# Layer-1 attention: score tiles in pairs, both masks of a pair in a row, and another order of a head

## What was changed

The mask matmuls move. A tile of an even step gets no mask in its own turn; the following odd step multiplies its own mask and, right behind it, that of the even tile, whose scores are only then announced (`a_s`) as complete. The lists of the three engines get another order. The number of matmuls, their sizes and the buffers stay.

```diff
-                if n1 == keys:
+                if i % 2:
 
                     nc.tensor.matmul(o[:, n1 - n0 - P:n1 - n0], IDB[:, :], MASKB[:, :], start=False, stop=False)
-                last = nc.tensor.matmul(o, QL[:, p, tile(tt)], KH[:, p, n0:n1], start=False, stop=True)
-            last.then_inc(sem("a_s"), 1)
+                    nc.tensor.matmul(s_view(i - 1)[:, -P:], IDB[:, :], MASKB[:, :], start=False, stop=True)\
+                        .then_inc(sem("a_s"), 1)
+                last = nc.tensor.matmul(o, QL[:, p, tile(tt)], KH[:, p, n0:n1], start=False, stop=bool(i % 2) or n1 < keys)
+            if i % 2:
+                last.then_inc(sem("a_s"), 1)
```

More of the change, by code:

```diff
@@ L869, in pe_head_1 @@
             if not early:
-                a_transpose(pe, g, 5)
+                a_values(pe, g, q, 2)
             a_scores(pe, h, p, 1)
             if not early:
-                a_values(pe, g, q, 2)
-                a_values(pe, g, q, 3)
-                a_values(pe, g, q, 4)
+                a_transpose(pe, g, 5)
                 a_transpose(pe, g, 6)
@@ L878, in pe_head_1 @@
             if not early:
+                a_values(pe, g, q, 3)
                 a_transpose(pe, g, 7)
+                a_transpose(pe, g, 8)
+                a_values(pe, g, q, 4)
             a_scores(pe, h, p, 3)
-            if not early:
-                a_transpose(pe, g, 8)
             a_scores(pe, h, p, 4)
@@ L886, in pe_head_1 @@
                 a_values(pe, g, q, 6)
-                a_values(pe, g, q, 7)
                 a_transpose(pe, g, 9)
@@ L890, in pe_head_1 @@
             a_scores(pe, h, p, 5)
+            if not early:
+                a_values(pe, g, q, 7)
             a_transpose(pe, h, 1)
+            a_transpose(pe, h, 2)
             if not early:
@@ L895, in pe_head_1 @@
             a_scores(pe, h, p, 6)
-            a_transpose(pe, h, 2)
+            a_transpose(pe, h, 3)
+            a_transpose(pe, h, 4)
             a_scores(pe, h, p, 7)
@@ L900, in pe_head_1 @@
                 pe.wait_ge(sem("kv_lo"), 1)
-            a_transpose(pe, h, 3)
             a_values(pe, h, p, 0)
             a_values(pe, h, p, 1)
-            a_transpose(pe, h, 4)
         def pe_drain(pe, h, p):
@@ L988, in act_head_1 @@
             g, q = h - 1, 1 - p
-            if not early:
-                a_turned_hi(act, g, q, 4)
-                a_exp(act, g, q, 7)
             if not final:
@@ L995, in act_head_1 @@
                 a_turned_hi(act, g, q, 5)
+                a_turned_hi(act, g, q, 6)
             a_exp(act, h, p, 0)
+            if not early:
+                a_turned_hi(act, g, q, 7)
             a_exp(act, h, p, 1)
             if not early:
-                a_turned_hi(act, g, q, 6)
                 a_out(act, g, q, 0)
-                a_turned_hi(act, g, q, 7)
+                a_turned_hi(act, g, q, 8)
             a_exp(act, h, p, 2)
-            if not early:
-                a_turned_hi(act, g, q, 8)
             a_exp(act, h, p, 3)
@@ L1007, in act_head_1 @@
                 a_turned_hi(act, g, q, 9)
-            a_exp(act, h, p, 4)
             a_turned_hi(act, h, p, 0)
             a_turned_hi(act, h, p, 1)
+            a_turned_hi(act, h, p, 2)
+            a_exp(act, h, p, 4)
             a_exp(act, h, p, 5)
@@ L1015, in act_head_1, with act_drain @@
                 a_out(act, g, q, 1)
-            a_turned_hi(act, h, p, 2)
+            a_turned_hi(act, h, p, 3)
             a_exp(act, h, p, 6)
-            a_turned_hi(act, h, p, 3)
-        def act_drain(act, h, p):
             a_turned_hi(act, h, p, 4)
             a_exp(act, h, p, 7)
+        def act_drain(act, h, p):
             a_turned_hi(act, h, p, 5)
@@ L1056, in dve_head_1 @@
             g, q = h - 1, 1 - p
-            if not early:
-                a_turned_lo(dve, g, q, 4)
             a_max(dve, h, p, 0)
@@ L1061, in dve_head_1 @@
                 a_turned_lo(dve, g, q, 5)
+                a_turned_lo(dve, g, q, 6)
             a_max(dve, h, p, 1)
             if not early:
-                a_weights(dve, g, q)
-                a_turned_lo(dve, g, q, 6)
+                a_turned_lo(dve, g, q, 7)
             a_max(dve, h, p, 2)
-            if not early:
-                a_turned_lo(dve, g, q, 7)
             a_max(dve, h, p, 3)
@@ L1071, in dve_head_1 @@
                 a_turned_lo(dve, g, q, 8)
+                a_turned_lo(dve, g, q, 9)
+                a_weights(dve, g, q)
+            a_turned_lo(dve, h, p, 0)
             a_max(dve, h, p, 4)
-            if not early:
-                a_turned_lo(dve, g, q, 9)
+            a_turned_lo(dve, h, p, 1)
             a_max(dve, h, p, 5)
-            a_turned_lo(dve, h, p, 0)
-            a_turned_lo(dve, h, p, 1)
+            a_turned_lo(dve, h, p, 2)
             a_max(dve, h, p, 6)
-            a_turned_lo(dve, h, p, 2)
             a_max(dve, h, p, 7)
             a_turned_lo(dve, h, p, 3)
+            a_turned_lo(dve, h, p, 4)
         def dve_drain(dve, h, p):
-            a_turned_lo(dve, h, p, 4)
             a_turned_lo(dve, h, p, 5)
```

## What the kernel has to compute

```python
scores = jnp.einsum('bthd,bshd->bhts', q, k) * scale
causal = jnp.tril(jnp.ones((t, t), dtype=bool))
scores = jnp.where(causal[None, None], scores, jnp.finfo(scores.dtype).min)
probs = jax.nn.softmax(scores, axis=-1)
out = jnp.einsum('bhts,bshd->bthd', probs, v).reshape(b, t, H * D)
return out @ wo
```

## Baseline

| what | value |
|---|---|
| time, median of 3 runs | 815.11 us (814.31 to 815.15) |
| time of the profiled execution | 814.32 us |
| its span | 812.5 us |
| PE busy | 730.2 us (90%) |
| DVE busy | 586.4 us (72%) |
| ACT busy | 549.2 us (68%) |
| POOL busy | 431.9 us (53%) |
| chain that ended last, PE | 70% |
| the same, DVE / ACT | 12% / 10% |

### One profiled run, no edit

The page is one execution under the profiler, slowest core; times in us unless marked ns, Lnnn a source line. Parts: engine busy times, 40 slices in busy tenths (PEclk is TensorE's granted clock), DMA queues, the critical chain, the costliest instruction groups (busy, mean ns, idle before and its releaser), DMA issues.

```text
span 812.5 us, 16101 instructions
## 1 busy us (share of the span) xinstructions
PE 730.2 (90%) x4856; PEld 607.5 (75%) x4856; DVE 586.4 (72%) x1050; ACT 549.2 (68%) x1114; POOL 431.9 (53%) x469
## 2 busy tenths in 40 slices
PE   2926999999789999999889599999999999999898
PEld 1614666666658899988678488888888888889687
DVE  5497788788659877883689677777777777767663
ACT  4445999999335666643536788888888888872450
POOL 5154666666243343420469647777677767745310
PEclk9966999999989999999999899999999999999999
DMA  4055663231069000000000000000000000003001
GB/s 142 1 237 203 181 196 64 52 66 38 1 190 238 1 0 0 0 1 1 1 0 1 1 14 14 15 26 13 13 13 26 13 13 13 26 15 117 1 1 52
DMA packets 41736, 40.68 MB, mean 50 GB/s; under 512 B 33312, under 2 KB 36128, under 8 KB 41248
## 3 DMA queue, kind: packets, MB, share of 16 engines
q1 hardware_dynamic: 41696, 40.18, 16.8%
HBM read 23.33 MB, written 9.50 MB: 40 GB/s over the span
## 4 chain that ended last, share of the span: by engine, by line
PE 70%; DVE 12%; ACT 10%; issue 4%; POOL 2%; DMA 1%; ACTq 0%; DVEq 0%; SPq 0%; POOLq 0%
PE PS L153 9%; PE PS L846 8%; PE PS L154 8%; PE PS L155 8%; PE PS L826 5%; PE PS L863 5%; PE PS L821 4%; PE PS L862 4%; PE PS L822 4%; ACT AT L362 4%; ACT AH L361 2%; PE PS L311 2%; PE PS L572 2%; PE PS L312 2%; DVE AL L387 2%
## 5 line engine op out<-in xcount | busy, mean ns | idle before, releaser
L1052 DVE TENSOR_TENSOR PTL<-PS,PTH 128x512 fp32r<-128x512 f32 (+1 forms) x160 | 101.4, 637 | 52.6 <-ACT PTH L975 52.1
L1040 DVE TENSOR_REDUCE NM<-PS 128x1 f32<-128x1024 f32 (+7 forms) x128 | 96.3, 753 | 25.4 <-PE PS L826 25.4
L975 ACT CAST PTH<-PS 128x512 fp32r<-128x512 f32 (+1 forms) x160 | 86.6, 543 | 30.6 <-PE PS L846 27.5
L968 ACT ACTIVATE PB<-PS,NM 128x1024 f32<-128x1024 f32 (+7 forms) x128 | 95.3, 746 | 10.1 <-DVE NM L1040 9.7
L362 ACT ACTIVATE AT<-PS 128x512 f32<-128x512 f32 (+1 forms) x160 | 86.2, 592 | 12.7 <-PE PS L274 12.7
L846 PE MATMUL PS<-IDF,PB 128*128 128x128 f32 x576 | 88.1, 276 | 1.3 <-DVE PTL L1052 1.2
L821 PE MATMUL PS<-KH,QH 128*128 128x512 f32 (+1 forms) x192 | 75.4, 393 | 8.1 <-DVE KL L1764 6.9
L862 PE MATMUL PS<-PTH,KVS 128*128 128x256 f32 x320 | 78.8, 282 | 0.0
L826 PE MATMUL PS<-KH,QL 128*128 128x512 f32 (+1 forms) x192 | 75.9, 396 | 0.0
L863 PE MATMUL PS<-PTL,KVS 128*128 128x256 f32 x320 | 75.7, 281 | 0.0
L846 PEld LDWEIGHTS PS<-IDF,PB 128*128 128x128 f32 x576 | 64.8, 140 | 7.6 <-issue 5.6
(11 more groups left out here) (298 smaller groups left out, 2155.1 us busy)
## 6 DMA issues: line engine op xcount, KB each, us to landing
l_stacks<-SLT SPq DMA_DIRECT2D x16, 512.0 KB, 3.8
LB<-l_rows SPq DMA_DIRECT2D x16, 256.0 KB, 3.4
WO<-in_wo SPq DMA_DIRECT2D x1, 3072.0 KB, 28.2
UP<-in_up SPq DMA_DIRECT2D x4, 640.0 KB, 5.0
DOWN<-in_down SPq DMA_DIRECT2D x4, 640.0 KB, 6.5
WQN<-in_wqn SPq DMA_DIRECT2D x1, 1536.0 KB, 6.6
WV<-in_wv SPq DMA_DIRECT2D x1, 1536.0 KB, 14.6
GU<-in_gu SPq DMA_DIRECT2D x1, 1536.0 KB, 6.7
```

The lines of the kernel that those rows point to most:

```text
L968: nc.scalar.activation(p_view(i), s_view(i), ACT.Exp, bias=stat(NM, p, i), accum_out=stat(LS, p, i))\
L975: nc.scalar.copy(PTH[:, n % 5, 0:w], PS[:, PT_BANKS[n % 2], 0:w]).then_inc(sem("a_ph"), 1)
L1040: nc.vector.tensor_reduce(stat(NM, p, i), s_view(i), axis=AX.X, op=ALU.max, negate=True).then_inc(sem("a_m"), 1)
L1052: nc.vector.tensor_tensor(PTL[:, slot, 0:w], PS[:, PT_BANKS[n % 2], 0:w], f(PTH[:, slot, 0:w]), ALU.subtract)\
```

## Forecast, written ahead of the run

The prediction took TensorE to set the pace in the attention stage. Mask saving 3.8 us plus 4 us of removed waits minus 3 us of new ones, put at about 4.5 us, gave 810.8 us, range 806.5 to 815.5.

## Timing with the edit

Change in run time: +1.2%.

The changed kernel takes 826.44 us (median of 4 runs, 825.38 to 827.32) against 815.13 us: a ratio of 1.0124, 95% interval 1.0107 to 1.014, so about 11 us slower. The profiled execution took 826.88 us, its span is 825.0 us.

The account below looks back on a forecast made before the run.

Parts of the forecast that it names:

- That TensorE sets the pace and each of its waits adds to the time: Attention stage of layer 1: TensorE, busy 31.98 of 32 us, sets the pace; saved matmul time comes off, added waits count.
- The price of a mask and what a second one behind it costs: Mask matmuls: one costs 0.12 us, a second right behind about 0.06; pairing saves 0.06 us per pair, 3.8 over 64.
- That grouping transposes saves nothing by itself: TensorE's transposes: moving them together gains nothing, since each short matmul exposes the load of its successor wherever it stands.
- The two waits of the old order go: TensorE's waits, 0.15 us before second transposes and 0.25 before next head's scores, shrink: perhaps 0.25 a head, 4 over 16.
- The new waits come to 0.2 us a head, 3 us in all: The 128-key score tile waits for an exponential behind the copy of group 7: about 0.2 us a head, 3 us lost.
- 3.8 + 4 - 3: The forecast's sum in us: mask saving 3.8, old waits removed 4, new waits 3 given back; stated as about 4.5.
- The strongest way to a slower time: Second score tile waits for the previous head's last exponential (shared bank): 0.5 us in each of 16 heads, about 819 us.

## Afterwards

### Why the prediction was wrong

A head makes eight score tiles (the scores of 128 queries each). VectorE takes their maxima, ScalarE their exponentials; TensorE transposes these in ten groups (0 to 9), ScalarE copies and VectorE subtracts what was transposed, and TensorE multiplies each group with the values (value group 0 to 9). ScalarE's output copies then free the bank that the next value groups write.

The main cause: in the new order TensorE stands still for ScalarE, with a smaller share of waits for VectorE. Waits on TensorE rose from 0.54 us to 2.32 us in a pair of heads, 0.9 us a head; the saving at the masks is 0.06 us a pair, four pairs a head. The difference is about 0.65 us, and the profile shows 0.57 us in each of heads 1 to 14, 8 of the 12.5 us between the two profiled executions. The new order without paired masks, timed alone, was slower by a ratio of 1.0168, more than the whole change (1.0124). And ScalarE is what holds it: with the second exponential moved ahead of a copy a head of the new order took 16.84 us, and with ScalarE's four output copies cut to 16 of 512 columns as well it took 16.26, while the same cut in the old order left a head at 16.34 us.

Point by point:

- *That TensorE sets the pace and each of its waits adds to the time* was right: the terms as measured, 0.24 us a head saved at the masks, 0.27 us of old waits gone and 1.16 us of new ones, give 0.65 us a head, and 0.57 was measured.
- *The price of a mask and what a second one behind it costs* was right: one mask costs 0.12 us, two in a row 0.18 us. What reached the end was less. The new order took 830.76 us with separate masks and 826.44 us with paired ones, 4.3 us for 3.8 forecast, but that agreement is in part luck: heads 1 to 14 took 17.04 and 16.91 us, 0.13 instead of 0.24 us a head, since the waits are about 0.1 us a head longer with paired masks, ahead of the transposes of groups 0 and 4 above all; in the profiled executions the rest lies outside these heads, 1.7 us of it ahead of the first one, where the pairing does nothing. The Trainium skill's page "TensorE: Matmul & The Clock Gate" gives, in its section on LDWEIGHTS, a load time in ns of the column count over 1.2, from which 107 ns for 128 columns is an estimate. The distance between starts fits it, since each further 128-column transpose in a row adds 0.11 us (four take 0.36 to 0.38 us, seven 0.71 us). The records of the loads themselves do not: they take 0.14 us for the transposes, 0.19 for scores and values and 0.10 for the masks, so that the load sets the distance is not shown.
- *That grouping transposes saves nothing by itself* was not tested alone, but the distances between starts fit it: three take 0.25 us and seven 0.71, and the matmul behind a run of them takes 0.08 us more, whatever the length of the run.
- *The two waits of the old order go* was right: neither 0.15 us ahead of the second group of transposes nor 0.25 us ahead of every other head's scores is left in the changed kernel.
- *The new waits come to 0.2 us a head, 3 us in all*: this step of the sum failed. The one wait that was foreseen, the 128-key score tile behind the second exponential, is 0.41 to 0.48 us. It was sized with four transposes at 0.60 us, the length of their record, where 0.36 to 0.38 us lie between the starts, and with the exponential at 0.46 us, which with the read of its sum behind it takes 0.57. Three waits were not seen: the value group 0 behind the output copies, 0.31 to 0.44 us, the transposes of group 4 behind VectorE, 0.22 us, and those of group 0, 0.12 us. In all 1.06 to 1.26 us a head, 16 us over heads 1 to 14. (The terms as stated, 3.8 + 4 - 3, also add up to 4.8 and not 4.5 us, which changes nothing.)
- The reason why they were not seen is that ScalarE was taken to have room, by its 27.89 busy us of 32. It has room as a mean, and the new order puts it where nothing waits. In the changed kernel ScalarE idles 1.15 us a head until the transposes of groups 1 and 2 are there, since its list has their copies ahead of the exponentials of the fifth and sixth score tile, and since VectorE's list has the fifth tile's maximum behind the subtraction of group 0, so that it ends only at 625.82 us; then two copies, two exponentials and two output copies run one behind the other, 3.8 us (625.38 to 629.18), while TensorE wants the output bank after 3.65 us (its matmul begins in effect at 629.34, 0.31 us of it a wait). In the old order the fifth tile's maximum and exponential ran ahead of the copies and subtractions of groups 0 and 1.
- Waits were also counted one by one, and they are links of one chain. With the second exponential moved ahead of the copy of group 7 the wait ahead of the score tile vanished, and the kernel took 826.43 us, the same: the wait came back, 0.25 us ahead of the transposes of group 0 and 0.15 us ahead of value group 5, since the output copies and the third exponential follow on ScalarE anyway. Only the wait ahead of value group 0 could be taken away alone: with that group and the next moved behind the next head's first scores a head took 0.36 us less.
- *The strongest way to a slower time*, the second score tile behind the last exponential of the head before, did not happen: the changed trace has no wait there. The outcome was slower by another way.
- The two ends were left out of the sum. The first head, which has no work of an earlier head to fill in, took 16.10 instead of 14.02 us: TensorE waits 1.62 us (before 1.14) for the second exponential and 1.10 us for the third. The last head took 1.14 us longer; there another copy of 0.93 us stands ahead of the output copies, as in the old order, and in the new one value group 0 waits 0.88 us for it.

The late announcement of the wide tiles, the other cause that was tested, is not what made the changed kernel slower, but the pairing is no free change. In the old order the paired masks alone made the kernel 4.2% slower (850.28 us): a head took 2.12 us more, and 1.47 us of it is a wait of the second transposes for a subtraction behind the late maximum.

Open: how much of the 0.22 us wait for VectorE could be taken away, and whether an order exists that keeps the 0.06 us a pair of masks without the waits; neither was tried. Nor was anything tried at the two ends: with ScalarE's copies cut, heads 1 to 14 were 0.08 us shorter than in the old order, yet the kernel took 820.1 us against 815.2 before, its first head 16.18 us against 14.02. The best order timed here that writes the whole output, with two value groups moved behind the next head's first scores, still took 823.97 us.

### What to carry to other kernels

An engine with 13% idle time may still decide: ask of a new order not how busy each engine is, but where in the period its idle time lies and what it must run without a gap between two demands of the engine that sets the pace. The Trainium skill's page "Perfetto Trace Analysis" (section "Optimization Strategy") tells to look for the gaps on the engine one optimizes and the semaphore behind each; in the changed trace that reading leads straight to ScalarE (0.19 us idle ahead of the score tile, released by an exponential), but in the trace before there were hardly gaps to read (31.98 of 32 us busy), and there it is the slack of each hand-over that has to be read. A wait that is taken away at one place of a chain can return at the next, as one of the two tried here did, so count chains, not waits; and a batch that saves time on one engine delays the first member's result, which has to be paid for in the others' order.

### What the runs showed of the hardware

After 6.85 us without matmuls TensorE begins the stage at the lower of its two clock levels (1.2 GHz, a granted clock of 0.50): a 512-wide matmul takes 0.63 us instead of 0.39. How long that lasted differed: 2.9 us in the kernel before (460.41 to 463.35) and in the changed one, 6 us in the profile of the kernel with one exponential moved ahead (463.84 to 469.80, granted clock 0.50). That one fell to the lower level again at 473.30 us, after waits of 0.45 and 1.11 us, and had 0.52 until 476.50; its mean granted clock from 463 to 482 us was 0.73. Its first head took 17.67 us, 1.57 us longer than in the changed kernel, whose first head has the same order, so a first head is compared with care.

A matmul that waited for ScalarE is recorded 0.05 us behind the end of what it waited for, in every head of the changed kernel, at the 128-key score tile and at value group 0 alike. It also takes longer than an unhindered one: 0.33 instead of 0.27 us at the 128-key score tile, 0.39 instead of 0.28 at the value group. By the pace of what follows, the hand-over costs about 0.11 us at the first and 0.16 us at the second; these are estimates from the starts.
